# Causal attention with a conditioning key: four turns of a tile written out, side work spread over the whole tile

### What is the reference?

```python
def ref(x, attn_bias, mask, g_in, null_attn_bias, null_kv, Wq, Wkv, Wo, g_out):   # x: (2, 2048, 512), H 16, DH 64
    xn = layernorm(x, g_in)
    q = (xn @ Wq).reshape(b, n, H, DH).transpose(0, 2, 1, 3) * DH ** -0.5
    k, v = split(xn @ Wkv)                        # one head, shared
    k, v = concat(null_kv[0], k), concat(null_kv[1], v)
    sim = einsum('bhid,bjd->bhij', q, k) + concat(null_attn_bias, attn_bias)
    sim = where(causal or masked, -max, sim)
    out = einsum('bhij,bjd->bhid', softmax(sim), v)
    out = out.transpose(0, 2, 1, 3).reshape(b, n, H * DH) @ Wo
    return layernorm(out, g_out)                  # and x + this is returned
```

### What was edited?

All four turns are written out. Units are put at distances in proportion to a cost (`COST`), from the first group of the tile on (in the last tile from the middle of its turn 1). Their order changes: x and all of q first, then att, k, v and out. As x units now stand at the tile's start, the rows of x for tile t+2 are loaded and normalised during tile t, and those for tile 1 ahead of tile 0. The output weights' preparation in tile 0 stands one turn earlier on VectorE and ScalarE, and the rows of the output of tile t-2 are finished and stored earlier.

```diff
-        BESIDE = [("x", 0), ("x", 1), ("att", 0), ("att", 1), ("q", 0), ("q", 1), ("att", 2), ("q", 2), ("att", 3),
-                  ("q", 3), ("out", 0), ("q", 4), ("q", 5), ("out", 1), ("q", 6), ("q", 7), ("out", 2), ("k", 0),
-                  ("v", 0), ("out", 3)]
+        BESIDE = [("x", 0), ("x", 1)] + [("q", i) for i in range(8)] + [
+            ("att", 0), ("k", 0), ("att", 1), ("v", 0), ("out", 0), ("att", 2), ("out", 1), ("att", 3), ("out", 2),
+            ("out", 3)]
+        COST = {"x": 4, "q": 12, "k": 12, "v": 10, "att": 4, "out": 24}
...
-            start_at, end_at = (TURNS - PEELED) * BODY * G, STEPS * G - AHEAD - scored(t) - 1
+            start_at = 0 if t + 1 < QT else 3 * BODY * G // 2
+            end_at, total, before = STEPS * G - AHEAD - scored(t) - 1, sum(COST[e[1]] for e in theirs), 0
             for i, e in enumerate(theirs):
-                at = start_at + i * (end_at - start_at) // len(theirs)
+                at = start_at + before * (end_at - start_at) // total
+                before += COST[e[1]]
...
-            with eng.Fori(int(t == 0), TURNS - PEELED) as it:
-                turn(it)
-            for it in range(TURNS - PEELED, TURNS):
+            for it in range(int(t == 0), TURNS):
                 turn(it)
...                                                  # SyncE
-                with eng.Fori(1, TURNS - 1) as it:
+                for it in range(1, TURNS - 1):
                     for k in range(4):
                         load_bias(t, it, k)
-
-                for k in range(bias_slots(t)):
-                    load_bias(t, TURNS - 1, k)
-                if t > 1:
-                    eng.wait_ge(y_ready, B * (t - 1))
-                    store(t - 2)
-                if t > 0:
-
-                    load_residual(t - 1)
-                for k in range(bias_slots(t), 4):
+                    if it == 1:
+                        if t > 1:
+                            eng.wait_ge(y_ready, B * (t - 1))
+                            store(t - 2)
+                        if t > 0:
+                            load_residual(t - 1)
+                        if t + 2 < QT:
+                            load_x(t + 2)
+
+                for k in range(4):
                     load_bias(t, TURNS - 1, k)
...                                                  # GpSimd
-                if t + 1 < QT:
-                    x_std(t + 1)
-                with eng.Fori(1, TURNS - PEELED) as it:
+                if t > 1:
+                    rows_out(t - 2)
+                for it in range(1, TURNS):
                     turn(it)
                     normalise(t, it - 1)
-                if t > 1:
-                    rows_out(t - 2)
-                for it in range(TURNS - PEELED, TURNS):
-                    turn(it)
-                    normalise(t, it - 1)
+                    if it == 2 and t + 2 < QT:
+                        x_std(t + 2)
...                                                  # ScalarE
-                        if t == 0 and isinstance(it, int) and it == TURNS - PEELED and f % 2 == 1:
+                        if t == 0 and it == 1 and f % 2 == 1:
                             wo_high(f // 2)
...                                                  # VectorE
+                if kind == "x" and i == B - 1:
+                    moments_x(1)
+            norm_x(1)
...
-                    if isinstance(it, int) and it == TURNS - PEELED and t + 1 < QT:
-                        norm_x(t + 1)
-                        if t == 0:
-                            wo_scales()
+                    if it == 2 and t + 2 < QT:
+                        moments_x(t + 2)
+                    if it == TURNS - 1 and t + 2 < QT:
+                        norm_x(t + 2)
+                    if it == 1 and t == 0:
+                        wo_scales()
```

More of the change, by code:

```diff
@@ L32 @@
 BODY = 8
-PEELED = 2
 EPS = 1e-5
@@ L180, in span @@
         def span(i, n):
-            return slice(i, i + n) if isinstance(i, int) else bass.ds(i, n)
+            return slice(i, i + n)
         def blocks(t):
@@ L259, in units_beside @@
         def units_beside(t, it, f):
-            x = BODY * len(groups(t)) * it + f if isinstance(it, int) else None
+            x = BODY * len(groups(t)) * it + f
             return [e for at, e in beside[t] if at == x]
@@ L271, in here @@
         def here(it, f, t):
-            return not isinstance(it, int) or locate(t, it, f)[0] < TURNS
+            return locate(t, it, f)[0] < TURNS
         def others(t, it, f):
-            if not isinstance(it, int):
-                return 0
             return sum(at + AHEAD < BODY * len(groups(t)) * it + f for at, _ in beside[t])
@@ L337, in load_bias @@
                 h = 4 * it + k
-                if isinstance(it, int) and h < S:
+                if h < S:
                     if t > 0:
@@ L353, in load_residual, with load_x @@
                               ).then_inc(xres_in, 16)
+            def load_x(t):
+                eng.wait_ge(unit_full, number[t - 1, "x", B - 1] + 1)
+                eng.dma_start(xin[:, :, :], x[:, t * P:(t + 1) * P, :].rearrange("b p d -> p b d")
+                              ).then_inc(x_in, 16)
+            load_x(1)
             eng.wait_ge(weights_ready, 1)
@@ L360, in _ @@
                     load_bias(t, 0, k)
-                if t + 1 < QT:
-                    eng.wait_ge(unit_full, number[t, "x", B - 1] + 1)
-                    eng.dma_start(xin[:, :, :], x[:, (t + 1) * P:(t + 2) * P, :].rearrange("b p d -> p b d")
-                                  ).then_inc(x_in, 16)
                 for k in range(2, 4):
                     load_bias(t, 0, k)
-                with eng.Fori(1, TURNS - 1) as it:
+                for it in range(1, TURNS - 1):
                     for k in range(4):
                         load_bias(t, it, k)
-                for k in range(bias_slots(t)):
-                    load_bias(t, TURNS - 1, k)
-                if t > 1:
-                    eng.wait_ge(y_ready, B * (t - 1))
-                    store(t - 2)
-                if t > 0:
-                    load_residual(t - 1)
-                for k in range(bias_slots(t), 4):
+                    if it == 1:
[7 more added lines that the diff above has]
+                for k in range(4):
                     load_bias(t, TURNS - 1, k)
@@ L447, in normalise @@
                 done = sum((2 + exps(e)) * TURNS for e in range(t)) + (2 + parts) * it
-                if not isinstance(it, int) or TURNS * t + it > 0:
+                if TURNS * t + it > 0:
                     eng.wait_ge(att_ready, it + TURNS * t)
@@ L511, in _ @@
             over_partitions(2, 14, 16)
+            x_std(1)
             first_bias(0)
@@ L518, in turn @@
                     null_shifts(t, it)
-                    if not isinstance(it, int) or it < TURNS - 1:
+                    if it < TURNS - 1:
                         null_starts(t, it + 1)
@@ L552, in unit @@
             def unit(n):
-                if not isinstance(n, int) or n >= TP:
+                if n >= TP:
                     eng.wait_ge(unit_free, n - TP + 1)
@@ L619, in scores @@
                 n = group_of(t, it, f)
-                if not isinstance(n, int) or n > 1:
+                if n > 1:
                     eng.wait_ge(biased, n - 1)
@@ L765, in p_high @@
                 n = group_of(t, it, f)
-                if not isinstance(n, int) or n > 3:
+                if n > 3:
                     eng.wait_ge(pv_done, n - 3)
@@ L835, in turn @@
                 def turn(it):
-                    last = isinstance(it, int) and it == TURNS - 1
+                    last = it == TURNS - 1
                     for f in range(BODY * G):
@@ L1095, in first @@
                 def first():
-                    if t + 1 < QT:
-                        moments_x(t + 1)
                     for f in range(AHEAD):
@@ L1114, in turn @@
                         if f == min(BODY * G - AHEAD - scored(t) + 5, BODY * G - 1) and (
-                                not isinstance(it, int) or TURNS * t + it > 0):
+                                TURNS * t + it > 0):
                             inverses(it + TURNS * t)
-                        if t == 0 and isinstance(it, int) and f % 2 == 1:
+                        if t == 0 and f % 2 == 1:
                             if it == 0:
                                 wo_maxes(f // 2)
-                            elif it == TURNS - PEELED:
+                            elif it == 1:
                                 wo_low(f // 2)
```

### What does the profiler show before the change?

How to read it: one execution, slowest core, us unless ns; L and a number is a source line. 1 busy time by engine, 2 the same in 40 slices (tenths; PEclk the granted TensorE clock), 3 DMA queues, 4 the chain that set the end, 5 groups by cost and what they waited for, 6 DMA issues and landing times. The chain is left out here.

```text
span 2058.2 us, 67281 instructions
## 1 busy us (share of the span) xinstructions
PE 1873.7 (91%) x24000; PEld 1517.3 (74%) x24000; DVE 1791.7 (87%) x4608; ACT 1534.4 (75%) x3597; POOL 464.5 (23%) x879
## 2 busy tenths in 40 slices
PE   1478989899999989999999999999999999999997
PEld 0367767777787777877878778777877877787776
DVE  6577787888888979899899899899899899989995
ACT  1376676767777768788798797788788778878874
POOL 3043452322232213122112122112112112101213
PEclk9679999999999999999999999999999999999998
DMA  3022322232232222222222322322222222322220
GB/s 119 21 55 72 92 92 69 80 91 91 88 102 87 93 68 91 92 93 103 95 95 96 97 94 98 104 94 95 91 103 96 86 108 96 108 83 104 103 104 32
DMA packets 54365, 184.31 MB, mean 90 GB/s; under 512 B 5857, under 2 KB 12513, under 8 KB 51042
## 3 DMA queue, kind: packets, MB, share of 16 engines
q1 hardware_dynamic: 52112, 172.25, 24.9%
q10 hardware_dynamic: 2002, 8.73, 2.1%
HBM read 164.18 MB, written 8.39 MB: 84 GB/s over the span
## 5 line engine op out<-in xcount | busy, mean ns | idle before, releaser
L714 ACT ACTIVATE pth<-tp 128x512 f16<-128x512 f32 (+3 forms) x1280 | 674.5, 532 | 146.9 <-PE tp L637 136.7
L866 DVE SCALAR_TENSOR_TENSOR ptl<-tp,pth 128x512 f16<-128x512 f32 (+3 forms) x1280 | 773.4, 605 | 8.4 <-ACT pth L714 7.4
L637 PE MATMUL tp<-ident,ps 128*128 128x128 f32 x4352 | 726.9, 283 | 17.5 <-ACT ps L758 14.1
L758 ACT ACTIVATE ps<-ps,rowmin 128x1024 f32<-128x1024 f32 (+7 forms) x768 | 687.8, 896 | 25.3 <-DVE rowmin L1068 25.3
L654 PE MATMUL op<-v,pth 128*128 128x64 f16 x4352 | 517.6, 193 | 12.9 <-DVE ptl L866 12.5
L658 PE MATMUL op<-v,ptl 128*128 128x64 f16 x4352 | 514.4, 193 | 0.0
L656 PE MATMUL op<-v,pth 128*128 128x64 f16 x4352 | 513.5, 193 | 0.0
L624 PE MATMUL sp<-k,qa 128*128 128x512 f16 (+3 forms) x1280 | 452.2, 353 | 63.2 <-DVE rowmin L1068 55.1
L637 PEld LDWEIGHTS tp<-ident,ps 128*128 128x128 f32 x4352 | 477.6, 142 | 37.8 <-ACT ps L758 15.7
L1068 DVE CUSTOM_DVE_ANT_0 ps<-sp,bs,rowmin 128x512 f32<-128x512 f32 (+3 forms) x768 | 492.8, 642 | 5.3 <-PE sp L626 1.5
L654 PEld LDWEIGHTS op<-v,pth 128*128 128x128 f16 x4352 | 406.8, 99 | 121.3 <-DVE ptl L866 16.8
(11 more groups left out here) (117 smaller groups left out, 2327.1 us busy)
## 6 DMA issues: line engine op xcount, KB each, us to landing
bs<-in_fside_16xSxS SPq DMA_DIRECT2D x16, 1024.0 KB, 4.8
bs<-in_fside_16xSxS SPq DMA_DIRECT2D x16, 960.0 KB, 4.6
bs<-in_fside_16xSxS SPq DMA_DIRECT2D x16, 896.0 KB, 4.4
bs<-in_fside_16xSxS SPq DMA_DIRECT2D x16, 832.0 KB, 4.3
bs<-in_fside_16xSxS SPq DMA_DIRECT2D x16, 768.0 KB, 4.2
bs<-in_fside_16xSxS SPq DMA_DIRECT2D x16, 704.0 KB, 4.0
bs<-in_fside_16xSxS SPq DMA_DIRECT2D x16, 640.0 KB, 3.9
bs<-in_fside_16xSxS SPq DMA_DIRECT2D x16, 576.0 KB, 4.0
```

Source lines behind the costliest of these rows:

```text
L637: ins = nc.tensor.transpose(tp[:, slot_of(t, it, f), i * P:(i + 1) * P], ps[:, j % 4, kb * P:(kb + 1) * P], ident[:, :])
L714: return nc.scalar.activation(dst, src, ACT.Copy, scale=scale)
L758: nc.scalar.activation(ps[:, j % 4, a:e], ps[:, j % 4, a:e], ACT.Exp, bias=rowmin[:, j, G - 1:G], scale=-1.0, accum_out=rsum[:, t % 2, c, ...
L866: return nc.vector.scalar_tensor_tensor(out=dst, in0=src, scalar=scale, in1=hi_half, op0=ALU.mult, op1=ALU.subtract)
```

### How long did it take before?

| | |
|---|---|
| time, median of 3 runs | 2057.1 us (2056.94 to 2058.23) |
| profiled execution, its span | 2058.2 us |
| TensorE matmul (PE) busy | 1873.7 us, 91% |
| VectorE (DVE) busy | 1791.7 us, 87% |
| ScalarE (ACT) busy | 1534.4 us, 75% |
| GpSimd (POOL) busy | 464.5 us, 23% |

### What was predicted before the run?

The prediction took TensorE to bound a tile once units were spread, with VectorE some per cent under it. Some 55 us gained over 15 tiles, against 8 us of costs at the start, gave 2010 us, range 1988 to 2040.

### What happened to the run time?

The edit cost 1.2% of the run time.

The changed kernel takes 2082.88 us (median of 4 runs, 2082.34 to 2084.68), the kernel before, measured beside it, 2057.61 us: a ratio of 1.0121 (95% interval 1.0107 to 1.0136). It is slower by 25 us, where 47 us faster was forecast.

What follows compares the result with a forecast made beforehand.

Steps and rivals of the forecast that it cites:

- The forecast gain itself, about 55 us: Whole kernel: 3 to 4 us a tile and a little more at the tiles' starts, over 15 tiles, before 8 us of costs.
- 1.24 us for a group of the first half and 1.19 us: Tile 14: about 59 groups per 73 us in the first half; 58 in 95 us, less 26 us of units, in the second.
- the forecast's 26 us of units: TensorE's time for a tile's units, all in the second half, from 1.32 us per q unit of 12 matmuls.
- 15 tiles give some 55 us: Gain of about 3 to 4 us a tile, a little more at tiles' starts, where q units need no scores.
- 181 to 184: Forecast us for tile 14 after the change; TensorE's need there was put at 128 x 1.18 + 26 = 177 us.
- The units fill the 0.05 us that TensorE waits in each group of the first half: Spread out, units use TensorE's 0.05 us wait per first-half group; no work goes away.
- VectorE's sum: VectorE's first-half rate over all groups plus about 15 us of units, claimed to stay some per cent under TensorE's.
- the way to the other side that the forecast named: VectorE, near its limit all tile, pays in-order waits at units; with tile 0's wait about 2068 us; slower had chance 0.07.
- The 8 us set aside for tile 0: Estimated cost of two more norm steps ahead of tile 0 and VectorE's earlier request for output-weight maxima in it.

### Why was the prediction wrong?

The kernel became 25 us slower (2082.9 against 2057.6 us), where a gain of 47 us to 2010 us was forecast.

**The main cause is a store put ahead of loads in one queue, which the forecast did not look at.** The change put the store of the output of tile t-2 earlier in the program of SyncE, which issues the loads: ahead of the bias loads of turns 2 and 3, behind which it had stood in the short tiles. Tiles 2 and 3 are short (66 and 77 us before the change, tile 14 185 us), the rows to be stored are not finished in time, and the loads behind the store go out late: VectorE stood 12.8 us in tile 2 and 13.5 us in tile 3 for bias rows, and the two tiles together grew by 26.4 us. With the store put back behind the loads of turn 2 in these two tiles alone, the kernel took 2058.75 us: 24.1 us came back. The sum of the forecast had entries for TensorE and VectorE and none for the queue, though the diff moved the store in plain sight.

**A second loss, also left out, was at the end.** The list that orders the units also orders those that stand behind the last tile, by themselves. There the last units that transpose the attention (att) came to stand behind units of the output projection (out) and, on VectorE, behind finished rows; TensorE stood 4.6 us for them ahead of the third out unit. Its granted clock was 0.63 and 0.59 (means over stretches at 1.2 and at 2.4 GHz) at the first and the third out unit, each after TensorE had stood still for some 4 to 5 us, and its matmuls there took up to 421 ns instead of 273. With all att units first again the kernel took 2073.85 us, 9.0 us less. With both put right it took 2048.96 us. So the two places cost 33.9 us, and the loops and the spread gave back 3.9 and 6.0 us.

**The forecast gain itself, about 55 us, was mis-sized nine times over.** The mended kernel (2048.96 us) stands 6.0 us below the old kernel with its loops written out (2054.96 us), so that is what the spread is worth, with what else moved with it. Between the traces of these two, tile 0 gives 7.5 us and tiles 10 to 15 together 10.1 us, but tiles 2 and 3 lose 6.3 us and tiles 8 and 9 7.2 us. Four steps of the sum failed.

- The forecast counted 1.24 us for a group of the first half and 1.19 us, units taken off, for one of the second, so that 0.05 us of TensorE's waiting in each group were there to be filled. It counted in two stretches of tile 14, 1670 to 1745 and 1745 to 1840 us, that are not its halves: these run from 1672.1 to 1752.3 and on to 1857.1 us. Over the whole halves, of 64 groups each, it is 80.2 / 64 = 1.25 us and, less the forecast's 26 us of units, 78.8 / 64 = 1.23 us. The difference is 0.02 us.
- "15 tiles give some 55 us." Tile 14 itself came out as forecast (3.4 us shorter, 181.6 us, where 181 to 184 were said), but it was the best of the late tiles, and others got longer. And even in tile 14 the gain did not come as said: in the mended kernel TensorE's waits fell as much in its second half (5.8 to 4.3 us) as in its first (6.0 to 4.2 us).
- "The units fill the 0.05 us that TensorE waits in each group of the first half." TensorE's waits can be worked out from the trace, as each gap between two starts less the usual gap behind a matmul of that kind (30th percentile), where that is over 20 ns. In tiles 9 to 14 of the old kernel they were 38.7 us in the first halves and 33.6 us in the second ones, which the forecast took for full; about 11 us of each lay within 6 us of the tiles' bounds. With the loops written out they were 36.4 and 33.7 us, in the mended kernel 35.0 and 29.9 us. That is 7.4 us less than in the old kernel in six tiles, 1.2 us a tile instead of 3 to 4, and against the loops written out only 1.4 us of it is in the first halves, which the units were to fill. TensorE goes on waiting there because VectorE now has units there too: with VectorE's work at q units cut, the waits of the first halves fell from 35.0 to 26.6 us and those of the second stayed at 29.9 us.
- VectorE's sum "stays some per cent under TensorE's", so it had no price in the sum. Over all of tile 14 that held (VectorE busy 170 of 181 us, TensorE 178), but the q units now stand in a half in which VectorE is busy 89.1 of 92 us; before, they stood in one where it was busy 92.9 of 104.8 us. VectorE goes through its program in order and stands at units until ScalarE has them (82 us at out units and 56 us at q units, about as long as before), and in that half it has little time to make up for it. With 56.0 us of its work at q units left out, the mended spread kernel got 18.8 us faster, and the old kernel with its loops written out, with units in the second half, 0.6 us. This is the way to the other side that the forecast named, with VectorE paying at each unit; it was held for unlikely, and it took 18.8 of the 49 us that are missing; 12.4 us of it came off tiles 2, 3, 8 and 9, which had lost 13.5. How the rest divides between the bounds of tiles and the handing on from TensorE to ScalarE to VectorE was not isolated, and neither were the units' order and their distances.

The Trainium skill, "Perfetto Trace Analysis", section "Optimization Strategy", says that where the most-contended engine changes over time, interleaving the regimes may help; here the kernel with all that moved with the units is 6.0 us of 2055 faster, once the store and the end are put right. The same page of the Trainium skill, section "Identifying the Most-Contended Engine", warns that matmul busy time is not a good measure of how close TensorE is to its roofline; this case agrees: TensorE is busy 78.34 of the 80.2 us of the first half of tile 14 in the old kernel, while the gaps there hold 6.0 us of waits, and those of the first halves of tiles 9 to 14 38.7 us in 407.8 us.

**What held.** A q unit takes TensorE 1.31 us in the changed kernel, 1.32 before. The units did even out the halves of tile 14, to 92 and 89 us. The 8 us set aside for tile 0 (two more norm steps, earlier maxima) were not lost: tile 0 got 4.9 us shorter, and the time to its first low half stayed at 76 us. Writing out the loops, which the sum gave no term, gained 3.9 us by itself (2054.96 against 2058.82 us).

### What carries over to other kernels?

When units move, follow every queue that moves with them: a store that waits for a slow engine holds up all loads behind it, and the shortest tile shows it first. A list that orders work in one place may order it in another; look at the end and the start by themselves. Read a rate between the bounds of what it is multiplied by (a half, a tile), and in a short tile too before one tile is multiplied by 15. Before counting on interleaving two regimes, measure the bounding engine's waits in both from start to start, and count what the in-order engines pay for each unit where they have no time to spare.

### What did the runs show of the hardware that was not expected?

The loops cost little and more code costs nothing that shows: written out, the old kernel ran 3.9 us faster, although more was fetched for it (its instruction queue moved 3.13 MB, that of the kernel with loops 2.56 MB, at 0.6 and 0.5% of the DMA engines' time).
